# Self attention: query squares by way of the identity, steps unrolled, the first step's projections between the norm's tiles, division of the probabilities on VectorE

**Profiler page.** One profiled execution on the slowest core, in us unless ns is written; L12 is line 12 of the kernel. 1 busy time (PEld: TensorE's weight loads), 2 busy tenths in 40 slices (PEclk: granted clock), 3 DMA queues, 4 the chain that ended last, 5 costly groups with the idle time before them and its releaser, 6 DMA issues. The chain is left out here.

```text
span 2454.2 us, 40647 instructions
## 1 busy us (share of the span) xinstructions
PE 2301.1 (94%) x13576; PEld 1938.5 (79%) x13576; DVE 1400.6 (57%) x3273; ACT 1167.4 (48%) x2793; POOL 1118.1 (46%) x1464
## 2 busy tenths in 40 slices
PE   5999999999999999988999999889989879999977
PEld 4888888888888888866888888768868867888856
DVE  3565665555555665655666666642246445666644
ACT  4555555555555555545454445320024435556531
POOL 5555455555555555434344333132146235446432
PEclk9999999999999999998999999989989879999988
DMA  3111111111001111002111110021024021000010
GB/s 104 35 38 38 37 37 37 37 37 37 28 15 35 37 37 35 12 30 92 44 44 43 43 43 17 1 86 38 14 79 111 2 67 28 16 17 14 1 31 35
DMA packets 88573, 93.81 MB, mean 38 GB/s; under 512 B 17760, under 2 KB 64992, under 8 KB 88416
## 3 DMA queue, kind: packets, MB, share of 16 engines
q1 hardware_dynamic: 88416, 91.99, 12.1%
HBM read 85.68 MB, written 6.29 MB: 37 GB/s over the span
## 5 line engine op out<-in xcount | busy, mean ns | idle before, releaser
L441 POOL TENSOR_TENSOR self_probs<-self_probs,self_rsum 128x256 f32<-128x256 f32 x256 | 157.1, 614 | 305.6 <-DVE self_rsum L589 305.6
L107 PE MATMUL quad<-self_w_lo,self_hT_hi 128*128 128x512 f32 x512 | 218.0, 426 | 0.0
L1812 POOL TENSOR_SCALAR latent_probs<-latent_probs,latent_rsum 128x320 f32<-128x320 f32 x128 | 137.2, 1083 | 168.9 <-DVE latent_rsum L1870 168.8
L109 PE MATMUL quad<-self_w_hi,self_hT_hi 128*128 128x512 f32 x512 | 202.6, 396 | 0.0
L108 PE MATMUL quad<-self_w_hi,self_hT_lo 128*128 128x512 f32 x512 | 200.8, 392 | 0.0
L758 ACT CAST self_probsT_hi<-turns 128x256 fp32r<-128x256 f32 x256 | 95.5, 373 | 153.8 <-PE turns L889 142.0
L749 ACT ACTIVATE self_probs<-quad,self_nmax,self_rms_q 128x256 f32<-128x256 f32 x256 | 145.9, 570 | 4.4 <-DVE self_nmax L582 4.2
L574 DVE TENSOR_REDUCE self_top<-quad 128x1 f32<-128x256 f32 x256 | 106.7, 417 | 38.5 <-PE quad L109 38.0
L456 POOL TENSOR_TENSOR self_w_lo<-self_raw,self_w_hi 128x384 fp32r<-128x384 f32 x120 | 120.0, 1010 | 2.1 <-ACT self_w_hi L698 2.1
L596 DVE TENSOR_TENSOR self_probsT_lo<-turns,self_probsT_hi 128x256 fp32r<-128x256 f32 x256 | 106.3, 415 | 24.7 <-ACT self_probsT_hi L758 24.0
L1968 ACT ACTIVATE latent_probs<-quad,latent_nmax 128x320 f32<-128x320 f32 x128 | 66.3, 523 | 102.6 <-DVE latent_nmax L1865 102.6
(11 more groups left out here) (361 smaller groups left out, 7683.3 us busy)
## 6 DMA issues: line engine op xcount, KB each, us to landing
self_raw<-in_L_attn_Wq_dram SPq DMA_DIRECT2D x16, 512.0 KB, 4.1
self_raw<-in_L_attn_Wk_dram SPq DMA_DIRECT2D x16, 512.0 KB, 5.1
self_raw<-in_L_attn_Wv_dram SPq DMA_DIRECT2D x16, 512.0 KB, 6.1
self_raw_o<-in_L_attn_Wo_dram SPq DMA_DIRECT2D x16, 512.0 KB, 6.7
context_raw_q<-in_L_xattn_q_dram SPq DMA_DIRECT2D x8, 1024.0 KB, 5.4
context_raw_o<-in_L_xattn_o_dram SPq DMA_DIRECT2D x8, 1024.0 KB, 5.2
experts_raw<-in_L_experts_dram SPq DMA_DIRECT2D x8, 1024.0 KB, 5.3
latent_raw<-in_L_xattn_q_dram SPq DMA_DIRECT2D x4, 768.0 KB, 4.9
```

The source lines that it names most:

```text
L107: pe.matmul(out, a_hi, b_lo, start=start, stop=False)
L109: return pe.matmul(out, a_hi, b_hi, start=False, stop=stop)
L441: pool.tensor_tensor(row, row, rsum[:, u % 4:u % 4 + 1].broadcast_to([P, SEQ]), ALU.mult)\
L1812: pool.tensor_scalar(row, row, rsum[:, j % 2, qc:qc + 1], None, ALU.mult)\
```

**Old kernel.**

| what | value |
|---|---|
| time, median of three (lowest, highest) | 2459.5 us (2458.68, 2459.65) |
| profiled execution, its own time | 2456.37 us |
| its span | 2454.2 us |
| TensorE busy | 2301.1 us, 94% |
| VectorE busy | 1400.6 us, 57% |
| ScalarE busy | 1167.4 us, 48% |
| GpSimd busy | 1118.1 us, 46% |
| division of self attention on GpSimd, 256 x 614 ns | 157.1 us |
| matmuls of query squares with ones, 512 x 128x1 | 60.6 us |
| instructions in the trace | 40647 |

**Computes.**

```python
def rmsnorm(x, w):
    var = jnp.mean(x * x, axis=-1, keepdims=True)
    return w * (x * jax.lax.rsqrt(var + 1e-06))

h = layernorm(x)
q = rmsnorm((h @ Wq + bq).reshape(b, n, 32, 128), gq)
k = rmsnorm((h @ Wk + bk).reshape(b, n, 32, 128), gk)
v = (h @ Wv + bv).reshape(b, n, 32, 128)
scores = jnp.einsum('bnhd,bmhd->bhnm', q, k) / np.sqrt(128)
attn = jax.nn.softmax(scores, axis=-1)
out = jnp.einsum('bhnm,bmhd->bnhd', attn, v).reshape(b, n, 32 * 128)
x = x + out @ Wo + bo
# then cross attention, experts, head attention, latent attention, adapted linear
```

**Modification.** The parts of it:

- Query squares: after the query is split, TensorE multiplies its low and high parts with an fp32r identity, which turns each 128x128 block so that tokens lie on partitions; ScalarE squares the turned block and VectorE sums over the head's dimension. The ones column goes. An addition of epsilon goes to GpSimd as an operation of its own.
- The division of the probabilities goes from GpSimd to VectorE.
- The phases are written out, without a loop, on every engine.
- x is loaded in two halves. The first step has a code of its own: the norm of four tiles, then keys and values of two chunks with the norm's other tiles between, then the rest of the step.
- The output bias gets the buffer of the query squares, so the output weights are loaded at the start.
- Several orders within a phase change, and the buffer of key squares has one place instead of two.

```diff
@@ queries, TensorE
-                def query_sums(st, h):
+                def turn_queries(st, h):
                     if st.live:
                         n, bank = use(TURN_USES, "q", h, st)
-                        pe.wait_ge(sq_q_ready, st.n * HPG + (h + 1))
+                        q, _ = use(PROJ_USES, "q", h, st)
+                        pe.wait_ge(proj_free, q + 1 + RING)
                         pe.wait_ge(turn_free, n + 1)
                         for c in range(CHUNKS):
-                            last = pe.matmul(core.turn[bank][:, c:c + 1], sq_q[:, at_chunk(c)], ones[:],
-                                             start=True, stop=True)
+                            out, at = core.turn[bank][:, at_chunk(c)], at_chunk(c)
+                            pe.matmul(out, qT.lo[:, st.ring, h, at], ident_r[:], start=True, stop=False)
+                            last = pe.matmul(out, qT.hi[:, st.ring, h, at], ident_r[:], start=False, stop=True)
                         last.then_inc(turn_ready, 1)
@@ queries, ScalarE and VectorE
                 def square_queries(st, h):
...
-                        act.activation(sq_q[:], core.proj[bank], ACT.Square, bias=bias_q[:, st.par, h:h + 1])\
+                        act.activation(sq_q[:], core.turn[bank], ACT.Square, scale=float(P) ** -0.5)\
                             .then_inc(sq_q_ready, 1)
-                def query_means(st, h):
+                def query_squares(st, h):
                     if st.live:
-                        n, bank = use(TURN_USES, "q", h, st)
-                        dve.wait_ge(turn_ready, n + 1)
-                        dve.tensor_scalar(ms_q[:, st.ring, h, :], core.turn[bank][:, 0:CHUNKS], 1.0 / P, eps,
-                                          ALU.mult, ALU.add).then_inc(turn_free, 1)
+                        dve.wait_ge(sq_q_ready, st.n * HPG + h + 1)
+                        dve.tensor_reduce(ss_q[:, h, :], sq_q[:].rearrange("p (c d) -> p c d", d=P), AX.X, ALU.add)\
+                            .then_inc(turn_free, 1)
@@ division: GpSimd's goes, VectorE's comes
-                        pool.tensor_tensor(row, row, rsum[:, u % 4:u % 4 + 1].broadcast_to([P, SEQ]), ALU.mult)\
-                            .then_inc(probs_ready, 1)
+                def divide(st, u):
+                    if st.live:
+                        dve.wait_ge(rsum_ready, st.n * UNITS + u + 1)
+                        dve.tensor_scalar(probs[:, u % 4, :], probs[:, u % 4, :], rsum[:, u % 4:u % 4 + 1], None,
+                                          ALU.mult).then_inc(probs_ready, 1)
@@ loads
-        bo = raw_o[:, 0, :]
+        bo = sq_q[:]
-                sp.dma_start(core.x[:], io["x"].rearrange("(c p) d -> p c d", p=P)).then_inc(x_loaded, 16)
-                sp.dma_start(core.ident[:], io["ident"]).then_inc(x_loaded, 16)
+                load_x(0)
+                sp.dma_start(core.ident[:], io["ident"]).then_inc(ident_loaded, 16)
                 load_w(0)
+                load_x(1)
...
                 load_bias(1, 1)
+                load_wo(0)
                 sp.wait_ge(w_ready, w_count(0))
                 load_w(1)
-                sp.wait_ge(core.bias_added, norm.biased + TC)
-                load_wo(0)
@@ the phases
-            for n in range(LOOP[0]):
-                at(n, n % 4)
-            with engine.Fori(0, (LOOP[1] - LOOP[0]) // 4) as i:
-                for j in range(4):
-                    at(i * 4 + (LOOP[0] + j), (LOOP[0] + j) % 4)
-            for n in range(LOOP[1], STEPS + 2):
-                at(n, n % 4)
+            for n in range(1, STEPS + 2):
+                phase(Step(n, 0), Step(n, 1), Step(n, 2))
@@ TensorE's order in a phase and its start
                 def phase(new, cur, old):
                     scores(cur, 0)
                     output(old, 1)
+                    turn_keys(cur, 2)
+                    turn_probs(old, 6)
                     weigh(old, 2)
-                    turn_keys(cur, 2)
                     keys_values(new, 0, 0)
-                    turn_probs(old, 6)
+                    turn_keys(cur, 3)
...
                     queries(new, 1, 1)
-                    query_sums(new, 0)
                     keys_values(new, 2, 0)
+                    scores(cur, 6)
                     turn_probs(cur, 3)
                     keys_values(new, 2, 1)
-                    query_sums(new, 1)
+                    turn_queries(new, 0)
+                    weigh(cur, 1)
                     keys_values(new, 3, 0)
-                    weigh(cur, 1)
+                    turn_probs(cur, 4)
                     keys_values(new, 3, 1)
-                    turn_probs(cur, 4)
+                    turn_queries(new, 1)
                     scores(cur, 7)
+                    output(cur, 0)
                     turn_probs(cur, 5)
-                    output(cur, 0)
-
-                pe.wait_ge(const_ready, 3)
-                norm.tensor(pe)
-                phases(pe, phase)
+
+                pe.wait_ge(ident_loaded, 16)
+                for i in range(CHUNKS):
+                    norm.turn(pe, i)
+                for c in range(2):
+                    keys_values(first, c, 0)
+                    keys_values(first, c, 1)
+                    for i in range(2):
+                        norm.turn(pe, CHUNKS + 2 * c + i)
+                pe.wait_ge(norm.hT_ready, norm.hT_done)
+                pe.wait_ge(ident_ready, 1)
+                for h in range(HPG):
+                    queries(first, h, 0)
+                    queries(first, h, 1)
+                    turn_keys(first, h)
+                for c in range(2, CHUNKS):
+                    keys_values(first, c, 0)
+                    keys_values(first, c, 1)
+                    turn_queries(first, c - 2)
+                phases(phase)
```

More of the change, by code:

```diff
@@ L133, in __init__, with statistics @@
         self.hT_chunks = lambda n: self.n0 + n
-    def vector(self, dve, after=lambda i: None):
+    def statistics(self, dve, i):
         c, n0 = self.c, self.n0
[L138 to L147, removed]
-        AHEAD = 3
[L150 to L155, removed]
+        dve.bn_stats(c.stats[:, i, :], c.x[:, i, :]).then_inc(self.stats_ready, 1)
+        dve.wait_ge(self.stats_ready, n0 + i + 1)
+        dve.bn_aggr(c.mv[:, i, :], c.stats[:, i, :]).then_inc(self.mean_ready, 1)
@@ new lines, in lo, with vector @@
+    def lo(self, dve, i):
+        c, chunk = self.c, self.columns(i)
+        dve.wait_ge(self.hi_ready, self.n0 + i + 1)
+        dve.tensor_tensor(self.pair.lo[:, :, chunk], c.turn[i % 2][:].rearrange("p (k t) -> p k t", k=KC),
+                          self.pair.hi[:, :, chunk].bitcast(F32), ALU.subtract).then_inc(self.hT_ready, 1)
+    def vector(self, dve, after=lambda i: None, tiles=range(TC)):
+        AHEAD = 3
+        for n in range(len(tiles) + AHEAD):
+            if n < len(tiles):
+                self.statistics(dve, tiles[n])
+            if n >= AHEAD:
+                self.lo(dve, tiles[n - AHEAD])
+                after(tiles[n - AHEAD])
@@ L172, in gpsimd, with turn @@
             for i in range(TC):
-                pool.wait_ge(self.h_ready, n0 + i + 1)
-                pool.tensor_tensor(c.x[:, i, :], c.x[:, i, :], self.bias, ALU.add).then_inc(c.bias_added, 1)
+                self.add_bias(pool, i)
+    def turn(self, pe, i):
+        c, n0 = self.c, self.n0
+        pe.wait_ge(self.h_ready, n0 + i + 1)
+        if i >= 2:
+            pe.wait_ge(self.hT_ready, n0 + i - 1)
+        for k in range(KC):
+            last = pe.transpose(c.turn[i % 2][:, k * P:(k + 1) * P], c.h[:, i % 2, k * P:(k + 1) * P],
+                                c.ident[:])
+        last.then_inc(self.turned, 1)
@@ L176, in tensor, with normalise @@
     def tensor(self, pe, after=lambda i: None):
+        for i in range(TC):
+            self.turn(pe, i)
+            after(i)
+    def normalise(self, act, i):
         c, n0 = self.c, self.n0
[L178 to L202, removed]
+        act.wait_ge(self.shift_ready, n0 + i + 1)
@@ new lines, in normalise, with hi, scalar @@
+        if i >= 2:
+            act.wait_ge(self.turned, n0 + i - 1)
+        act.activation(c.h[:, i % 2, :], c.x[:, i, :], ACT.Identity, bias=c.shift[:, i:i + 1],
+                       scale=c.rstd[:, i:i + 1]).then_inc(self.h_ready, 1)
+    def hi(self, act, i):
+        c = self.c
+        act.wait_ge(self.turned, self.n0 + i + 1)
+        act.copy(self.pair.hi[:, :, self.columns(i)],
+                 c.turn[i % 2][:].rearrange("p (k t) -> p k t", k=KC)).then_inc(self.hi_ready, 1)
+    def scalar(self, act, after=lambda i: None, tiles=range(TC)):
+        for n in range(len(tiles) + 1):
+            if n < len(tiles):
+                self.normalise(act, tiles[n])
+            if n >= 1:
+                self.hi(act, tiles[n - 1])
+                after(tiles[n - 1])
@@ L232, in self_attention, with __init__ @@
```

(131 more changed lines are left out.)

305 lines of the change are left out of this document (137 added, 168 removed).

**Outcome.** The kernel needs nearly the same time, 0.43% less.

| kernel | median (lowest to highest) | against before |
|---|---|---|
| before | 2459.06 us (2457.28 to 2459.65, 5 runs) | |
| after | 2448.98 us (2444.13 to 2449.74, 5 runs) | 0.9957, 95% interval 0.9942 to 0.9971 |

The change takes 10.1 us, 0.4%, off the median. The profiled execution of after took 2448.98 us with a span of 2446.9 us. In it VectorE is busy 1517.8 us instead of 1400.6, GpSimd 981.5 instead of 1118.1, and TensorE 2304.5 instead of 2301.1. The work has moved from GpSimd to VectorE, and TensorE has as much to do as before.

A forecast was written before the change was run, and what follows sets the result against it. The prediction took TensorE to bound the stage. The head's 13 us, the query squares' 4 and 3 from stalls, loop turns and last divisions made 20 us less, 2439.5 us, with 2423 to 2455 us as the range.

The forecast's parts named there:

- the head: Start of the kernel, where TensorE idles 13.1 us from 15 to 60 us: about 13 us less.
- the query squares: Steady part: eight 128-column matmuls replace the query sums, 0.80 to 0.85 us a head instead of 0.89, 3 to 5 us less.
- the last term: Fewer stalls, no loop turns and a shorter chain of the last divisions: some 3 us less together.
- TensorE bounds the stage, and the division's engine doesn't matter: From 400 to 600 us TensorE is busy 198.8 of 200 us; moving the division from GpSimd to VectorE changes little.
- the closed gap: Head: loading the output weights early removes TensorE's 8.13 us gap ending at 41.53 us and about 2 us of slow clock.
- the earlier start: Head: half of x loading first, and projections between the norm's tiles, start projection some 5 us earlier.
- the exposed chain: Head: the first step's chain through all four engines is exposed once and gives back about 2 us.
- The way to the other side: Query squares: 128-column fp32r matmuls take 0.24 us, 1.92 us a head, 66 us more, 2509 us; chance of slower 0.07.

**Why the prediction held in its range and missed in most of its terms.**

The main cause: the gain of 10.1 us comes from two plain parts of the change, the phases written out without a loop and the output bias out of the buffer of the raw output weights, so that these load early. The kernel before with these two alone took 2440.6 us, 17.9 less than before; the rest of the change gave 7 to 8 us of that back. The forecast was 2439.5 us, with 2423 to 2455 us as the range, and the measured time is 2448.98 us. Half of the forecast gain came, and the time lies in the range because the range is wide: the head gave 8 us less than its term, the query squares 4 less, and the last term came out near by two errors that cancel.

Where the gain sits is read from the 128 additions of output blocks into the residual, four for each of 32 steps, matched between the traces; the lead of the kernel after is 5.2 us at the first, 13.5 us at the 117th, and 9.9 us at the end of the self attention.

- **TensorE bounds the stage, and the division's engine doesn't matter: right.** TensorE is busy 200.0 us of 200 after, VectorE rose from 59% to 71%, and a phase takes 32.37 us against 32.39 before. The kernel after with the old orders in its last two phases, and the division still on VectorE, took 2442.0 us, so the division doesn't hold up the end either.
- **The head, forecast at 13 us less: mis-sized, measured 6.7 us at the first scores and 5.2 us at the first output addition.** The step that failed was the head's sum: it took the closed gap (8.1 us, and 2 us of slow clock) and the earlier start (5 us) as parts that add up. The gap did close, and the bias's buffer alone, in the kernel before, gave 8.3 us at both places (2451.88 us, 7.8 less than before). But half a norm ahead of the projections doesn't make the weights ready. ScalarE splits them only after its four tiles, from 16.3 us on, VectorE forms the low parts until 22.8 us, and TensorE stood 7.14 us for them. It started 3.8 us earlier (22.9 instead of 26.7 us), stopped again for 2.29 us at 35.3 us, for the low part of the norm's last tiles, and ran matmuls at half clock after both stops, 0.43 us apart instead of 0.23. The new start as a whole cost 1.6 us against the buffer change alone at the first scores and 3.1 us at the first addition, as TensorE stood another 1.50 us between them. The forecast put 2 us on the exposed chain, and missed the wait for the weights and that the clock was low again after both new stops.
- **Query squares, forecast at 3 to 5 us less: wrong, measured nothing.** The expected pace held: eight matmuls of 128 columns at 0.11 us, where the old ones had one column and 0.10 us. But the 0.80 to 0.85 us a head left out the longer distance to the start after the matmul behind them, 0.17 instead of 0.12 us, which the 0.89 us of the old sums had in it; so a head costs 0.90 us against 0.89. With four of the eight left out the stage ended 29.6 us earlier, 0.116 us each, and 0.112 in the steady part alone: these sums still take 64 x 0.90 = 58 us of TensorE. That the swap of weights is what sets the 0.11 us is argued, as no run parts it from another fixed price.
- **"Fewer stalls, no loop turns and a shorter chain of the last divisions", forecast at some 3 us together: the total near by luck, the parts mis-sized.** The loop was the largest single item of the steady part. At each of five turns after gains 1.6 us, 8.0 in all; the engines of the kernel before stop there 2.2 to 2.6 us and wait for nothing that the profile shows. With the loop alone written out the kernel took 2449.79 us, 9.9 less than before, and its trace has 6.3 of the 8.0 us. With the loop written out on ScalarE alone, the engine on which the stop shows, it took 2458.36 us, no less than before beyond the noise, since VectorE then stopped instead. The end went the other way: the last two phases lost 3.6 us, as the orders made for full phases leave TensorE standing up to 2.16 us, 9.5 us in all against 6.1. 8.0 - 3.6 = 4.4 us. With the old orders there the kernel took 2442.0 us, but in its trace 3.7 us of the gain come from a clock that stayed up, and two kernels with the same orders and the same stops at the end differ in that too.
- **The sum.** Forecast: 13 + 4 + 3 = 20. Measured, to the end of the stage: 5.2 + 0 + 8.0 - 3.6 = 9.6, with 0.3 us of slow drift between the turns 9.9, and 10.1 by the medians.
- **The way to the other side**, a 128-column matmul as slow as one of 512 columns, didn't come about: it takes 0.11 us, not 0.24.

The signs of the loop's price were there in the trace of before: between 100 and 1000 us ScalarE waits 11.4 us in five pieces for nothing that the profile shows, and TensorE loses 6.1 us in five pieces in the same places. Averages over 200 us hide them; a list of one engine's waits with their count shows a loop at once.

**What to carry to other kernels.**

Before a change of arithmetic, list the waits of the bounding engine with their counts: a wait that comes once in each turn of a loop, with another engine idle for no shown reason, can be the price of the turn (1.6 us here, with bodies of four phases), and here it stayed when one engine alone was written out and went when all were. A rewritten start is worth what its last wait allows: follow the operand that TensorE needs first, here the low parts of the weights, before moving anything else, and try the one-line fix (a buffer, an early load) by itself. An order that fills the bounding engine in a full phase may be the wrong one when the pipeline runs empty. There the clock can fall too, by 2.5 us between two kernels with the same order at the end, so count the stops apart from the clock before a gain is put down to an order.

**What the runs showed of the hardware.**

- The turn of a loop was not a matter of one engine here. With ScalarE's loop gone, VectorE stood 2.5 us at each turn, where it had seemed to wait for ScalarE.
- An fp32r matmul of 128 columns with new weights costs 0.11 us of TensorE, and the fp32 ones of a single column that it replaced cost 0.10: the columns hardly count there.
- The same stops left TensorE at either clock level. At the end of the stage TensorE stood for 0.92, 0.28, 0.62, 0.92 and 1.08 us in the kernel before, and its last twelve matmuls started 0.43 us apart; with the same stops to 0.01 us, in the kernel with the loop written out and the bias moved alone, they started 0.23 us apart. After stops of 0.76, 1.68 and 0.51 us six matmuls started 0.43 us apart in after, and after 0.76, 1.68 and 0.52 us they started 0.23 us apart in the kernel with half of the query's matmuls. That is one trace of each, and what decided it is open.
- The same instructions behind the self attention took 1351.7 to 1361.4 us in eight traces, so a difference of a few microseconds is read from matched instructions and not from the whole time.
